# Attention feeds and expert fetches reordered, weights levelled, and squares moved to ScalarE in a four-layer perceiver kernel

## The edit

The cross attentions load the stacked queries inside the first stage, as soon as their stores have landed; the biased heads (layers 2 and 3) also load the keys of two heads there. The rows of ones come by a DMA in place of a GpSimd memset. The three parts of one item go out by one DMA, not three, and the queries come in by three, not six. In layer 1 the mean of each head is taken out of the weights (`level`) in place of the projected rows. Squares in layers 0 and 1 are made by ScalarE from PSUM. The expert weights have two counters, and `chosen_experts` (layer 2) fetches a pair's first-product weights once the first product that used the buffer is done.

```diff
+    def fetch_wide(self, sp, e):
+        for dst, src in self.wide:
+            sp.dma_start(dst[:, e % self.buffers, :, :], kxn(src[e])).then_inc(*self.wide_in[e % self.buffers].step(16))
+    def fetch_narrow(self, sp, e):
+        for dst, src in self.narrow:
+            sp.dma_start(dst[:, e % self.buffers, :, :], kxn(src[e])).then_inc(*self.narrow_in[e % self.buffers].step(16))
...
                 def widen(p):
-                        pe.wait_ge(*weights.arrived(e))
+                        pe.wait_ge(*weights.wide_arrived(e))
...
                 def narrow(p):
+                    for e in range(p * SIDE, (p + 1) * SIDE):
+                        pe.wait_ge(*weights.narrow_arrived(e))
...
-                for e in range(weights.buffers, E):
-                    sp.wait_ge(*down.reached((e - weights.buffers) // SIDE + 1))
-                    weights.fetch(sp, e)
+                held = weights.buffers // SIDE
+                for p in range(held, NP):
+                    sp.wait_ge(*up.reached(p - held + 1))
+                    for e in range(p * SIDE, (p + 1) * SIDE):
+                        weights.fetch_wide(sp, e)
+                    sp.wait_ge(*down.reached(p - held + 1))
+                    for e in range(p * SIDE, (p + 1) * SIDE):
+                        weights.fetch_narrow(sp, e)
...
             # split_columns, layers 2 and 3
             def _(sp):
+                keys.ones(sp)
+                landed = lambda i: stored[i % RING].reached(stores_by(i, RING))
+                half = DT + (len(items) - DT) // DT
                 for i, (_, store, j, width, _) in enumerate(items):
                     sp.wait_ge(*rest.reached(i + 1))
-                    for k in range(PARTS):
-                        sp.dma_start(store(k, j), part[:, k, i % RING, 0:width]).then_inc(*stored[i % RING].step(16))
+                    for dst, src in store(j, part[:, :, i % RING, 0:width]):
+                        sp.dma_start(dst, src).then_inc(*stored[i % RING].step(16))
+                    if i == DT + 1:
+                        for q in range(DT):
+                            sp.wait_ge(*landed(q))
+                        queries.fetch(sp)
+                    if i == half + 1:
+                        for k in range(half - RING, half):
+                            sp.wait_ge(*landed(k))
+                    if i > half and keys.fetched < EARLY:
+                        keys.fetch(sp)
...
-                stack_queries(act, qs, qd, queries_in)
...
-                    nc.gpsimd.memset(ks[STACK:STACK + ROWS_T, :, :], 1.0).then_inc(*ones_in.step())
...
                 # norm_and_split, layers 0 and 1: ScalarE
+                    if n >= 2:
+                        act.wait_ge(*spread.reached(n - 1))
                     for u in range(tiles[n]):
                         i = before[n] + u
                         act.wait_ge(*made.reached(i + 1))
-                        nc.scalar.copy(rows[:, n % ROWS, u, :], core.bank[i % 3][:, 0:D]).then_inc(*kept.step())
+                        nc.scalar.copy(rows[:, n % ROWS, u, :], core.bank[i % 3][:, 0:D])
+                        nc.scalar.activation(sq[:, n % 2, u * NH:(u + 1) * NH, :].rearrange("p h w -> p (h w)"),
+                                             core.bank[i % 3][:, 0:D], ACT.Square).then_inc(*kept.step())
...
-                    nc.gpsimd.tensor_tensor(sq[:, 0:tiles[n] * NH, :], batch(n), batch(n), ALU.mult).then_inc(*squared.step())
...
-                def sums(n):
-                    dve.wait_ge(*kept.reached(before[n + 1]))
-                    nc.vector.tensor_reduce(mean[:, 0:tiles[n] * NH], batch(n), AX.X, ALU.add).then_inc(*summed.step())
-                def centre(n):
-                    dve.wait_ge(*summed.reached(n + 1))
-                    nc.vector.scalar_tensor_tensor(out=batch(n), in0=wide(mean, n), scalar=-1.0 / HD, in1=batch(n),
-                                                   op0=ALU.mult, op1=ALU.add).then_inc(*centred.step())
+                def level(weight, mean):
+                    by_head = weight.rearrange("p k (h w) -> p (k h) w", w=HD)
+                    chain(nc.vector.tensor_reduce(mean[:], by_head, AX.X, ALU.add))
+                    nc.vector.scalar_tensor_tensor(out=by_head, in0=mean[:].unsqueeze(2).to_broadcast([P, DT * NH, HD]), scalar=-1.0 / HD,
+                                                   in1=by_head, op0=ALU.mult, op1=ALU.add).then_inc(*levelled.step())
```

More of the change, by code:

```diff
@@ L1519, in stack_keys, with __init__, fetch, of @@
     for parts in (3, 2, 1):
-        eng.dma_start(dst[row:row + parts * HD, :], kd[h, 0:parts, :, :]).then_inc(*landed.step(16))
+        eng.dma_start(dst[row:row + parts * HD, :], kd[h, :, 0:parts, :]).then_inc(*landed.step(16))
         row += parts * HD
 STACK_DMAS = 3
+class Keys:
+    def __init__(self, core, ks, kd, ring):
+        self.core, self.ks, self.kd, self.ring, self.fetched = core, ks, kd, ring, 0
+        self.ones_landed = core.counter("ones_landed")
+        self.landed = [core.counter(f"stack_in{i}") for i in range(ring)]
+        self.since = [c.count for c in self.landed]
+    def fetch(self, sp):
+        h = self.fetched
+        stack_keys(sp, self.of(h), self.kd, h, self.landed[h % self.ring])
+        self.fetched += 1
+    def of(self, h):
+        return self.ks[:, h % self.ring, :]
+    def arrived(self, h):
+        return self.landed[h % self.ring].reached(16 * STACK_DMAS * (h // self.ring + 1), since=self.since[h % self.ring])
+    def ones(self, sp):
+        rows = self.ks.shape[0] - STACK
+        sp.dma_start(self.ks[STACK:STACK + rows, :, :].rearrange("p r (c b) -> p (r c) b", b=BANK),
+                     self.core.unit_rows[0:rows, :].unsqueeze(1).to_broadcast([rows, self.ring * S // BANK, BANK])
+                     ).then_inc(*self.ones_landed.step(16))
+    def ones_in(self):
+        assert self.ones_landed.count > 0
+        return self.ones_landed.sem, self.ones_landed.count
+class Queries:
+    def __init__(self, core, qd, copies):
+        self.qd, self.copies, self.landed = qd, copies, core.counter("queries_in")
+    def fetch(self, sp):
+        for qs in self.copies:
+            stack_queries(sp, qs, self.qd, self.landed)
+    def all_in(self):
+        return self.landed.sem, self.landed.count
 def start_context(core, sp, src):
@@ L1534, in start_context, with stores_by, split_columns @@
     core.context_in = landed.sem, landed.count
-def split_columns(core, jobs, values):
+def stores_by(i, ring):
+    return 16 * (i // ring + 1 + (PARTS - 1) * (i % ring < DT))
+def split_columns(core, jobs, values, queries, keys):
     nc = core.nc
@@ L1618 @@
 LATE = 16
+RING = 5
+LARGEST_RING = 4
+EARLY = 2
 class Values:
@@ L1651, in stack_queries, with exponentials @@
 def stack_queries(eng, qs, qd, landed):
-    for i in range(SLOTS):
-        eng.dma_start(qs[i * HD:(i + 1) * HD, :, :], qd[Q_PART[i]]).then_inc(*landed.step(16))
-def exponentials(core, oT, qs, qd, kd, values, scale):
+    row = 0
+    for part, times in enumerate((3, 2, 1)):
+        eng.dma_start(qs[row:row + times * HD, :, :].rearrange("p h q -> p (h q)"),
+                      qd[part].rearrange("d h q -> d (h q)").unsqueeze(1).to_broadcast([HD, times, NH * T])).then_inc(*landed.step(16))
+        row += times * HD
+def exponentials(core, oT, qs, keys, values, scale):
     nc = core.nc
@@ L1666, in exponentials @@
     STEPS = NH * GROUPS
-    RING = 5
     AFTER = 4
     LEAD = PER_HEAD + AFTER + 2
[L1670 to L1673, removed]
+    shifted, weighed, mixed, scored, topped, best, parted, turned, placed, out_ = (core.counter(x) for x in (
+        "shifted", "weighed", "mixed", "scored", "topped", "best", "parted", "turned", "placed", "put"))
+    here = keys.fetched > 0
     waiting = min(values.early + WAITING, ST)
@@ L1684, in _ @@
             def _(sp):
-                for h in range(NH):
-                    if h == 1:
-                        sp.wait_ge(*queries_in.reached(16 * SLOTS))
+                for h in range(keys.fetched, NH):
                     if h >= RING:
                         sp.wait_ge(*shifted.reached((h - RING + 1) * GROUPS))
-                    stack_keys(sp, ks[:, h % RING, :], kd, h, stack_in[h % RING])
+                    keys.fetch(sp)
+                    if h == 0:
+                        keys.ones(sp)
                 core.spare.fetch_weights(sp)
@@ L1895, in cross @@
         vp = core.vp
         values = Values(core, vp, w.get("v"), LATE if "v" in w else 0)
-        heads(core, store_k, store_q, w, values)
+        qs = sb("qs", [STACK + ROWS_M, NH, T], BF16)
         with core.scratch() as sb2:
-            qs = sb2("qs", [STACK + ROWS_M, NH, T], BF16)
-            attention(core, oT, qs, qd, kd, values, scale)
+            copies = [qs[0:STACK]]
+            if attention is largest:
+                qt = sb2("qt", [STACK + ROWS_T, NH, T], BF16)
+                copies.append(qt[0:STACK])
```

(43 more changed lines are left out.)

125 lines of the change are left out of this document (58 added, 67 removed).

## What the kernel has to compute

```python
x = x + _L0_xattn_ref(_layernorm(x), ctx_1024, ...)   # q, k: rms norm by head, then rotary
x = x + _L0_attn_ref(...); x = x + _L0_ffn_ref(...)
x = x + _L1_xattn_ref(_layernorm(x), ctx_1024, ...)   # q, k: layer norm by head, gain and bias
x = x + _L1_attn_ref(...); x = x + _L1_ffn_ref(...)   # top 2 of 8 experts, F 896, gated
x = x + _L2_xattn_ref(_layernorm(x), ctx_1024, ...)   # q, k with bias, no norm
x = x + _L2_attn_ref(...); x = x + _L2_ffn_ref(...)   # 8 experts choose 64 tokens each, F 1024
x = x + _L3_xattn_ref(_layernorm(x), ctx_1024, ...)   # q, k with bias, softmax over the top 32 of 4096
x = x + _L3_attn_ref(...); x = x + _L3_ffn_ref(...)   # top 2 of 8 experts, F 1024

def _layernorm(x, g, b):                              # L1: over the 16 columns of one head
    mu = jnp.mean(x, axis=-1, keepdims=True)
    var = jnp.mean(jnp.square(x - mu), axis=-1, keepdims=True)
    return (x - mu) * jax.lax.rsqrt(var + LN_EPS) * g + b
```

## Where the time went without the edit

| | us or share |
|---|---|
| median of three runs | 2210.41 |
| PE busy | 1804.0 (82%) |
| DVE busy | 1323.0 (60%) |
| ACT busy | 1001.3 (45%) |
| POOL busy | 261.7 (12%) |
| layer 0 normalisation, 28 to 143 us: DVE, ACT, POOL busy | 89.47, 46.57, 59.25 |
| layer 1 normalisation, 500 to 597 us: DVE, ACT, POOL busy | 75.64, 46.40, 31.37 |
| layer 2 split, 1094 to 1141 us: PE, DVE, ACT busy | 31.76, 30.88, 22.28 |
| layer 3 split, 1535 to 1581.5 us: PE, DVE, ACT busy | 30.64, 31.05, 22.77 |

### One profiled run, no edit

How to read it: one execution, slowest core, us unless ns; L and a number is a source line. 1 busy time by engine, 2 the same in 40 slices (tenths; PEclk the granted TensorE clock), 3 DMA queues, 4 the chain that set the end, 5 groups by cost and what they waited for, 6 DMA issues and landing times. The chain is left out here.

```text
span 2211.3 us, 32607 instructions
## 1 busy us (share of the span) xinstructions
PE 1804.0 (82%) x11841; PEld 1048.9 (47%) x11884; DVE 1323.0 (60%) x3420; ACT 1001.3 (45%) x1491; POOL 261.7 (12%) x500
## 2 busy tenths in 40 slices
PE   4659998887199997899949998766489999956499
PEld 3534444565134445688713443533134444424388
DVE  3958885558488863322358885332578888627400
ACT  1436665424446662111235665311257777724232
POOL 2550000002410000000030000000212212200000
PEclk9879999999579996799978999888779999967599
DMA  4153320001443301144163230423622122000142
GB/s 129 45 140 66 65 56 1 20 17 36 129 86 69 67 1 48 51 168 158 65 167 76 58 63 1 172 77 110 161 47 44 30 44 44 2 3 1 66 163 81
DMA packets 97649, 156.36 MB, mean 71 GB/s; under 512 B 19669, under 2 KB 80936, under 8 KB 90859
## 3 DMA queue, kind: packets, MB, share of 16 engines
q1 hardware_dynamic: 96523, 150.28, 25.2%
q10 hardware_dynamic: 960, 3.93, 1.2%
HBM read 127.18 MB, written 27.00 MB: 70 GB/s over the span
## 5 line engine op out<-in xcount | busy, mean ns | idle before, releaser
L2480 DVE MAX8 I-17030cand<-psum 128x8 f32<-128x128 f32 x1024 | 232.4, 288 | 63.2 <-PE psum L2311 59.4
L1800 DVE TENSOR_REDUCE I-6556pm<-psum 128x1 f32<-128x512 f32 x256 | 172.7, 691 | 48.1 <-PE psum L1701 44.3
L1800 DVE TENSOR_REDUCE I-1130pm<-psum 128x1 f32<-128x512 f32 x256 | 172.4, 690 | 46.7 <-PE psum L1701 43.6
L1800 DVE TENSOR_REDUCE I-12269pm<-psum 128x1 f32<-128x512 f32 x256 | 172.7, 691 | 43.8 <-PE psum L1701 40.0
L2396 ACT ACTIVATE I-17028penalty<-psum 128x1024 bf16<-128x1024 f32 x128 | 131.0, 1023 | 120.9 <-PE psum L2332 120.1
L1775 ACT ACTIVATE I-6554pT<-psum 128x1024 f32<-128x1024 f32 x128 | 131.0, 1023 | 89.8 <-PE psum L1725 89.4
L1775 ACT ACTIVATE I-12267pT<-psum 128x1024 f32<-128x1024 f32 x128 | 131.0, 1023 | 89.0 <-PE psum L1725 88.6
L1775 ACT ACTIVATE I-1128pT<-psum 128x1024 f32<-128x1024 f32 x128 | 130.9, 1023 | 62.7 <-PE psum L1725 62.2
L2403 ACT ACTIVATE I-17029p<-psum 128x1024 f32<-128x1024 f32 x128 | 130.4, 1019 | 1.8 <-PE psum L2349 1.5
L1701 PE MATMUL psum<-I-6553ks,I-6552qs 96*128 96x512 bf16 x256 | 104.1, 409 | 33.2 <-DMA I-6552qs<-query_parts 31.2
L1701 PE MATMUL psum<-I-12266ks,I-12265qs 96*128 96x512 bf16 x256 | 104.1, 409 | 29.0 <-DMA I-12265qs<-query_parts 27.0
(11 more groups left out here) (646 smaller groups left out, 3330.9 us busy)
## 6 DMA issues: line engine op xcount, KB each, us to landing
I-15580up_w<-in_L_ffn_w SPq DMA_DIRECT2D x8, 1024.0 KB, 9.2
I-15581down_w<-in_L_ffn_w SPq DMA_DIRECT2D x8, 1024.0 KB, 11.3
I-29922up_w<-in_L_ffn_w SPq DMA_DIRECT2D x8, 1024.0 KB, 5.0
I-29923down_w<-in_L_ffn_w SPq DMA_DIRECT2D x8, 1024.0 KB, 7.6
I-10764up_w<-in_L_ffn_w1T SPq DMA_DIRECT2D x8, 896.0 KB, 4.7
I-10765gated_w<-in_L_ffn_w3T SPq DMA_DIRECT2D x8, 896.0 KB, 7.5
I-10766down_w<-in_L_ffn_w2T SPq DMA_DIRECT2D x8, 896.0 KB, 9.5
key_parts<-I-268part SPq DMA_DIRECT2D x48, 128.0 KB
```

What stands on the lines that cost most here:

```text
L1800: nc.vector.tensor_reduce(pm[:, h % 2, t, c:c + 1], core.bank[4 + r % 2], AX.X, ALU.max).then_inc(*topped.step())
L2480: last = nc.vector.max(ranks[:, c * IN_TILE + u, :], sets[:, u])
```

## A guess before measuring

Each stage was taken to have its own limit, so gains were summed by stage: 23 + 10 + 9 + 5 + 2 + 2 + 5 = 56 us, giving 2154 us, with a range of 2126 to 2180.

## Timing with the edit

Faster: a run takes 4.5% less time than it did.

The changed kernel took 2110.53 us (median of four runs, 2108.6 to 2113.56), against 2208.23 us before: a ratio of 0.9551, 95% interval 0.9516 to 0.9586, or 97.7 us less. The forecast was 2154 us, in a range of 2126 to 2180: the direction was right, the time lies 43.5 us under the forecast, and the gain is 42 us larger than the 56 us forecast.

The account below looks back on a forecast made before the run.

Parts of the forecast that it names:

- Experts: Layer 2's experts: TensorE's waits of 13.00 and 12.98 us for a pair's weights all but vanish, 23 us gained.
- Start of attention in layers 2 and 3: Waits of 13.00 and 14.50 us move into the half-busy stage before; a few us given back, 10 and 9 gained.
- Layer 0's normalisation: VectorE keeps its work and sets the pace; without GpSimd's squares beside it and in its chain, 5 us gained.
- 2 at its end: Start of layer 0's attention: most of the wait for loads is already hidden behind values, so 2 us gained.
- Layer 1's normalisation: VectorE loses centring and a reduction; ScalarE gains 34 squares, 13 us on 46.40, and takes the pace: 2 us gained.
- 5 at the start of its attention: Start of layer 1's attention: its first keys must still be fetched after the block begins, so 5 us gained.

## Afterwards

### Why the prediction was right in direction and 42 us short

**The main cause.** The kernel is 97.7 us faster because three things that set the pace of its stages were relieved. VectorE in the two normalisations lost centring and GpSimd's interference: with squares on GpSimd again and an idle centring on VectorE the changed kernel took 26.1 us more. The stores of the key parts came to fill the DMA engines in place of half of them, because the change also turned the order of these parts in DRAM from (head, part, column) to (head, column, part): with the old order alone it took 27.0 us more. And layer 2's expert weights were fetched earlier: 23.5 us of that stage went, with the two waits of 13.00 and 12.98 us shrunk to none and 3.39. The last is read from the two traces and was not tried by itself. The three make 76.6 of the 97.7 us; most of the rest lies in layer 1 and is argued below, not shown.

**Experts, 23 us forecast, 23.5 measured: right.** The forecast had TensorE's two waits for a pair's weights all but vanish, once the first-product weights are fetched right after the first product. The stage is 23.5 us shorter; 3.39 us of the second wait stayed, as that fetch stood in SyncE's queue behind one that still waited for a second product.

**Start of attention in layers 2 and 3, 10 and 9 us forecast, 13.6 and 11.1 measured: right in size, with a reason that missed the condition.** The forecast took the DMA engines of the split stage to be half idle, because their share there was about a half, and gave a few us back for the loads that move in. The loads did hold the stores up: ScalarE waited 2.02 and 4.32 us behind them in layer 2. But half was all that the stores could use: the store of an item had 8 heads as its slowest dimension, and with stores alone queued, at the end of layer 1's normalisation, the share stood at 0.54 and 184 GB/s; with 128 rows, stores alone reached 1.01 and 340 GB/s at the same place. With the old order and the early loads the two stages take 56.0 and 57.3 us, against 58.6 and 56.9 before any change: moving the loads gains next to nothing there. It is the new order that makes room for them; what the order gains without the early loads was not tried. The forecast never spoke of the order of the parts, so that the size came out near was in part luck.

The Trainium skill, in "DMA: Bandwidth & Descriptors", section "Why a DMA increments its semaphore by 16 and not by 1", says that the number of DMA engines of a transfer is the largest one up to 16 that divides the slowest dimension of both sides. The trace agrees: with stores alone, 8 heads gave a share of 0.52 to 0.54, and 128 rows one of 1.01.

**Layer 0's normalisation, 5 us forecast (and 2 at its end), 21.3 measured: the mechanism was right, its size was not.** The forecast had VectorE pace this stage and lose only some interference when the squares leave GpSimd. With squares on GpSimd again 13.9 of the 21.3 us come back, and with squares there that nobody waits for 13.6, so it is the running beside VectorE that costs, and not the wait. The forecast's 5 us had no sum behind it, though the mean times of VectorE's operations before the change showed the size:

```profile
L2128 DVE TENSOR_TENSOR I-267full<-I-267full,I-268part 128x512 f32<-128x512 f32 (+1 forms) x18 | 17.0, 982 | 1.4 <-ACT I-268part L2019 1.4
L2108 DVE TENSOR_TENSOR I-256rows<-I-256rows,I-264root 128x1024 f32<-128x1024 f32 (+1 forms) x9 | 13.1, 1457 | 0.1
...
L2134 DVE TENSOR_REDUCE I-263total<-I-258sq 128x64 f32<-128x1024 f32 (+1 forms) x9 | 10.3, 1148 | 5.6 <-POOL I-258sq L2065 5.6
```

A scaling of 1024 elements took 1457 ns beside 1148 for a reduction of as many, and a subtraction of 512 took 982, against 1156 and 691 in the changed kernel. The order of the stores gave 4.8 us more; the last 2.6 us are open.

**Layer 1's normalisation, 2 us forecast (and 5 at the start of its attention), 32.8 measured: this step failed.** The forecast said that VectorE loses the centring and a reduction, that ScalarE, with 34 squares of 381 ns more, takes over the pace, and that little is left. ScalarE does take over, but much is left. By the forecast's own figures the work of the engine that sets the pace falls from VectorE's 75.64 us to 46.40 + 13 = 59.4 us of ScalarE's, 16 us less; its 2 us had no row behind it. In the changed kernel (478 to 545 us) ScalarE is busy for 55.38 us and VectorE for 44.85. ScalarE's time is 20.3 us under VectorE's 75.64 before, and the stretch from the last query product to the last turned tile fell by 21.7 us, from 77.0 to 55.3.

Two terms were off as well. The price of a square was read from the length of a copy; in a row of copies and squares the next one starts 0.25 to 0.28 us after the last, so four squares add about 1.1 us to a job and not 1.5, and ScalarE's busy time grew by 9.0 us and not by 13. And VectorE lost more than a centring and a reduction (10.4 and 10.3 us): its scaling, stretched by GpSimd's squares, had taken 21.3 us and now took 10.5.

Run by run, an idle sum and centring on VectorE gave 10.1 us back in this stage, squares on GpSimd 0.5 (less than the 3.5 us of idle ones, as ScalarE was relieved of its own), squares and centring together 10.7. The old order of the stores gave 7.3 back, most of it between the last turned tile and the first scores. The start of the attention block without the queries' loads is 5.0 us shorter, as forecast: 12.7 us from the first key load to the first scores before, 7.7 after. The remaining 10 us or so no run brought back. The traces show a candidate. Before the change the square had to wait for the real centring, and each of the eight squares of a full job then ran beside the scaling. With squares on GpSimd and an idle centring together, only one of the eight stretched a scaling (to 2.40 us); the later ones ran mostly beside reductions. These are the scalings before, and then in that run:

```profile
L2105 DVE TENSOR_TENSOR I-5831out<-I-5830rows,I-5838root 128x1024 f32<-128x1024 f32 (+1 forms) x9 | 21.3, 2371 | 0.3
```

```profile
L2208 DVE TENSOR_TENSOR I-5801out<-I-5800rows,I-5810root 128x1024 f32<-128x1024 f32 (+1 forms) x9 | 11.7, 1297 | 0.3
```

The difference, 9.6 us of the engine that sets the pace, is the size of the rest. That it is the rest was not tried and stays open.

### What to carry to other kernels

A DMA share that stays near one half while stores are queued need not be spare capacity: look at the slowest dimension of the transfer before moving loads beside it. Here 8 heads gave 0.54, and the same scratch tensor ordered so that a store has 128 rows gave 1.01. Before giving elementwise work to GpSimd, compare the mean times of VectorE's two-input operations in that stage with a reduction of the same size; if they are longer, GpSimd costs the engine that it is meant to relieve. When an edit hands the pace to another engine, start from the difference of the two busy sums (here 75.64 and 59.4 us), and forecast less only with a reason. And price a row of short ScalarE operations by the distance between their starts in the timeline, not by their length.

### What the runs showed of the hardware

Three stores of 128 KB cost no more than one of 384 KB when each has 128 rows as its slowest dimension (2110.98 and 2110.53 us). Putting a broadcast of 3, 2 or 1 copies outermost in the queries' loads, with the old order of the stores, held the stores behind them back by 14.80 us in layer 2, where the old order of the stores with the loads unchanged held them back by 5.40 us at the same place. ScalarE's copies and squares of 256 columns out of PSUM overlap: lengths of 0.43 to 0.47 us, starts 0.25 to 0.27 us apart.
